# Per-sequence adapters in a two-layer network: from four adapters per tile to a plan of two, with B of all blocks fetched by four transfers

**Profile.** The page is one execution under the profiler, slowest core; times in us unless marked ns, Lnnn a source line. Parts: engine busy times, 40 slices in busy tenths (PEclk is TensorE's granted clock), DMA queues, the critical chain, the costliest instruction groups (busy, mean ns, idle before and its releaser), DMA issues.

```text
span 1066.7 us, 18815 instructions
## 1 busy us (share of the span) xinstructions
PE 1047.6 (98%) x5888; PEld 947.4 (89%) x5888; DVE 497.7 (47%) x1130; ACT 222.5 (21%) x299; POOL 148.4 (14%) x268
## 2 busy tenths in 40 slices
PE   7999999799999999999999999999999999999997
PEld 5888888699999999999999999999999999999997
DVE  5777745544444444444444444444444444444433
ACT  4433422211111111111111111111111111111111
POOL 2110001111111111111111111111111111111110
PEclk9999999899999999999999999999999999999999
DMA  8788768666666667766666666666666766667663
GB/s 275 251 297 307 253 212 267 189 195 204 204 204 200 191 189 202 203 199 191 196 194 199 192 192 187 194 193 192 196 188 200 203 193 187 191 194 203 194 169 82
DMA packets 117951, 217.86 MB, mean 204 GB/s; under 512 B 21025, under 2 KB 75810, under 8 KB 117538
## 3 DMA queue, kind: packets, MB, share of 16 engines
q1 hardware_dynamic: 77250, 124.73, 39.4%
q10 hardware_dynamic: 25632, 46.15, 14.5%
q0 software_dynamic: 15040, 46.61, 13.7%
HBM read 157.52 MB, written 59.90 MB: 204 GB/s over the span
## 4 chain that ended last, share of the span: by engine, by line
PE 94%; DMA 2%; DVE 1%; ACTq 1%; issue 0%; ACT 0%; SPq 0%; DVEq 0%; POOL 0%
PE acc L929 25%; PE rot L839 8%; PE rot L840 8%; PE rot L841 8%; PE acc L839 7%; PE acc L841 7%; PE acc L840 7%; PE aux L839 4%; PE aux L840 4%; PE aux L841 4%; PE rot L904 3%; PE rot L920 2%; PE rot L919 2%; PE aux L919 1%; PE aux L920 1%; PE acc L920 1%
## 5 line engine op out<-in xcount | busy, mean ns | idle before, releaser
L929 PE MATMUL acc<-wd,z_hi 128*128 128x288 f32 x1364 | 237.0, 296 | 0.0
L929 PEld LDWEIGHTS acc<-wd,z_hi 128*128 128x128 f32 x1364 | 200.2, 189 | 0.1
L929 PE MATMUL acc<-wd,z_lo 128*128 128x288 f32 x682 | 145.8, 295 | 0.0
L839 PE MATMUL rot<-wg_hi,xs_hi 128*128 128x384 f32 (+2 forms) x384 | 142.5, 371 | 0.9 <-ACT s_sb L511 0.9
L841 PE MATMUL rot<-wg_hi,xs_lo 128*128 128x384 f32 (+2 forms) x384 | 141.9, 370 | 0.0
L840 PE MATMUL rot<-wg_lo,xs_hi 128*128 128x384 f32 (+2 forms) x384 | 141.9, 369 | 0.0
L929 PEld LDWEIGHTS acc<-wd,z_lo 128*128 128x128 f32 x682 | 110.0, 189 | 0.0
L765 DVE TENSOR_TENSOR s_sb<-s_sb,acc 128x512 f32<-128x512 f32 (+2 forms) x48 | 30.3, 631 | 168.7 <-PE acc L920 168.7
L765 DVE TENSOR_TENSOR s_sb<-s_sb,rot 128x384 f32<-128x384 f32 (+2 forms) x48 | 30.3, 632 | 167.9 <-PE rot L920 167.2
L482 ACT CAST xs_hi<-xt_in 128x512 fp32r<-128x512 f32 x31 | 19.2, 621 | 313.2 <-issue 286.8
L396 POOL DMA_DIRECT2D xt_scratch<-yx x32 | 18.0, 562 | 465.0 <-DVE yx L656 465.0
(11 more groups left out here) (157 smaller groups left out, 1721.9 us busy)
## 6 DMA issues: line engine op xcount, KB each, us to landing
adn_sb<-adn_scratch SPq DMA_DIRECT2D x128, 176.0 KB, 3.8
act_scratch<-y ACTq DMA_DIRECT2D x31, 704.0 KB, 3.9
z<-act_scratch ACTq DMA_DIRECT2D x124, 176.0 KB, 4.5
a_sb<-a_scratch SPq DMA_DIRECT2D x128, 128.0 KB, 4.6
b_sb<-b_scratch SPq DMA_DIRECT2D x128, 128.0 KB, 3.0
b_sb<-b_scratch SPq DMA_DIRECT2D x128, 120.0 KB, 2.4
b_sb<-b_scratch SPq DMA_DIRECT2D x128, 96.0 KB, 2.2
x_scratch<-y_out SPq DMA_DIRECT2D x8, 1024.0 KB, 5.3
```

What stands on the lines that cost most here:

```text
L839: nc.tensor.matmul(out, wh, xh, start=first, stop=False, skip_group_check=True)
L929: mm = nc.tensor.matmul(banks[h], part[:, f], wd[:, w, h * DH:(h + 1) * DH], start=(f == 0 and part is z_hi and w == 0), stop=False, skip_ ...
```

**Timings so far.**

- median of 3 runs: 1069.2 us (1067.06 to 1071.24)
- profiled execution: 1068.29 us, span 1066.7 us
- TensorE busy (matmuls): 1047.6 us, 98% of the span
- VectorE, ScalarE, GpSimd busy: 497.7, 222.5, 148.4 us
- chain that ended last: TensorE 94%, DMA 2%
- DMA: 217.86 MB, mean 204 GB/s
- longest waits of TensorE: 5.9 us (for `st`, in tile 1), 5.4 us (at the start)
- first A matmul of tile 0, of tile 2: at 163.2 us, at 210.9 us
- granted clock, 175 to 210 us: 0.90 of full speed; 1.00 in every stretch before it

**Reference program.**

```python
def lora_add(base, inp, A, B):
    Ab = A[layer_idx][lora_indices]
    Bb = B[layer_idx][lora_indices]
    t = jnp.einsum('bri,bni->bnr', Ab, inp)
    return base + jnp.einsum('bor,bnr->bno', Bb, t) * SCALE
gate = lora_add(jnp.einsum('bnh,fh->bnf', x, W_gate), x, A_gate, B_gate)
up = lora_add(jnp.einsum('bnh,fh->bnf', x, W_up), x, A_up, B_up)
act = jax.nn.silu(gate) * up
down = lora_add(jnp.einsum('bnf,hf->bnh', act, W_down), act, A_down, B_down)
...
x = x + _L0_cond_ref(x, itok_B_0_7, L0_cond_W, L0_cond_Wr, L0_cond_A, L0_cond_B)
x = x + _L1_cond_ref(x, L1_cond_W_gate, ..., itok_B_2_6, 0)
```

**Change tried.** The program now plans on the chip, from the adapter numbers, an order of the sequences in which a tile names at most two adapters. VectorE does this in small operations during chunks 1, 2, 3 and 5 of layer one (`plan_counts`, `plan_sums`, `plan_bins`, `plan_batches`, together about 50, not shown), with a few small transfers through DRAM. Tiles are loaded, and results stored, by four transfers each, one per sequence at its planned place; the first tile is loaded when all of layer one is stored. The two A matrices lie in 64 columns ahead of the weights and are part of the first gate product. The masked numbers of two adapters, in high and low part, fill the 128 rows of one matmul; TensorE turns them by transposes, between the halves of down. Down has 32 extra columns in place of 64. B of all three blocks is fetched by four transfers (two adapters, each twice) when the last block of the tile is summed.

```diff
+NA = 2
+AW = NA * 2 * R1
+DW = D + NA * R1
+PCH = BATCH // NCH
 DH = DW // 2
...
-            def gather_a(named):
-                for b, e in enumerate(named):
-                    sp.dma_start(a_sb[:, b].bitcast(F32), a_dram[bass.ds(e, 1)].rearrange("e p c -> (e p) c")).then_inc(a_landed, 16)
-            def gather_b(named, fb):
-                for b, e in enumerate(named):
-                    sp.dma_start(b_sb[SEQ * b:SEQ * b + SEQ, 2 * FO[fb]:2 * FO[fb] + 2 * FN[fb]].bitcast(F32),
-                                 b_dram[fb][bass.ds(e * (2 * R1), 2 * R1)]).then_inc(b_landed[fb], 16)
...
+            def gather_a(two):
+                for j, e in enumerate(two):
+                    sp.dma_start(wg[:, :, 2 * R1 * j:2 * R1 * j + 2 * R1].bitcast(F32),
+                                 a_dram[bass.ds(e, 1)].rearrange("e p (k c) -> (e p) k c", c=2 * R1)).then_inc(a_landed, 16)
+            def gather_b(two):
+                for j, e in enumerate(two):
+                    for h in range(2):
+                        at = 2 * R1 * (2 * j + h)
+                        sp.dma_start(b_sb[at:at + 2 * R1].bitcast(F32), b_dram[bass.ds(e * (2 * R1), 2 * R1)]).then_inc(b_landed, 16)
...
+            gather_bd(two)
+            gather_adn(two)
             sp.wait_ge(x1_ready, KD * NCH)
-            sp.dma_start(x1_v[:, :, (NCH - 1) * N:], y_out[:]).then_inc(x1_stored, 16)
+            store_x1(NCH - 1)
+            sp.wait_ge(xt_landed, 16 * BPT)
             for q in range(2):
                 sp.dma_start(wd_stage[q][:], wdn[:, 2 * q:2 * q + 2]).then_inc(wd_first_landed[q], 16)
...
                     sp.wait_ge(t_summed, i + 1)
-                    gather_a(named)
+                    gather_a(two)
...
-                if has(at, 1):
-                    sp.wait_ge(up_summed, NB * i + 1)
-                    gather_b(named, 0)
+                    gather_adn(earlier_two)
                 if at >= 2 and has(at, 0):
                     sp.wait_ge(out_summed, i - 1)
-                    gather_bd(before)
...
                 if has(at, 1):
-                    for fb in range(1, NB):
-                        sp.wait_ge(up_summed, NB * i + fb + 1)
-                        gather_b(named, fb)
+                    sp.wait_ge(up_summed, NB * i + 3)
+                    gather_b(two)
...
-                pool.wait_ge(xt_turned, i)
-                pool.dma_start(xt_in[:], x1_v[:, :, bass.ds(i * P, P)]).then_inc(xt_landed, 16)
+                four = batches(i)
+                after(pool, xt_turned, i)
+                for q, b in enumerate(four):
+                    pool.dma_start(xt_in[:, q].rearrange("p k t -> p (k t)"),
+                                   x1_dram[bass.ds(b, 1)].rearrange("b p c -> (b p) c")).then_inc(xt_landed, 16)
...
+            pool.wait_ge(batch_landed, 16)
+            pool.wait_ge(x1_stored, 16 * NCH)
+            load_tile(0)
             store_turned(0)
-            pool.wait_ge(x1_stored, 16 * NCH)
             nc.gpsimd.memset(y[:, 3, NF - 1, :], 0.0).then_inc(y_zeroed, 1)
...
+                                                    op0=ALU.is_equal, op1=ALU.mult))
+                plan(red(ad_col[:], work[:], AX_X, ALU.add))
+                nc.vector.tensor_copy(batch_col[:], ad_col[:]).then_inc(batch_done, 1)
+                plan(ts(m_row[:], m_row[:], float(SEQ), index[:], ALU.mult, ALU.is_gt))
+                nc.vector.tensor_scalar(own[:, :, 0], m_row[:], LORA_SCALE, None, ALU.mult).then_inc(own_done, 1)
+                nc.vector.tensor_scalar(own[:, :, 1], m_row[:], -LORA_SCALE, LORA_SCALE, ALU.mult, ALU.add).then_inc(own_done, 1)
...
+            PLAN = {1: plan_counts, 2: plan_sums, 3: plan_bins, 5: plan_batches}
...
-                else:
-                    tile_lo(0, 0)
...
+            tile_lo(0, 0)
+            dve.wait_ge(own_done, 2)
...
+            def own_t(i, s):
 
                 dve.wait_ge(t_summed, i + 1)
-                nc.vector.tensor_tensor(t_own[:], t_ps.rearrange("p (b c) -> p b c", b=BPT),
-                                        own[:].unsqueeze(2).to_broadcast([P, BPT, 4 * R1]), ALU.mult).then_inc(t_masked, 1)
+                mine = own[:, bass.ds(i, 1)].rearrange("p i a -> p (i a)")
...
+                                        mine.unsqueeze(2).to_broadcast([P, NA, 2 * R1]), ALU.mult).then_inc(t_masked, 1)
                 dve.wait_ge(t_masked, i + 1)
-                nc.vector.tensor_reduce(t_sum[:].rearrange("p g r -> p (g r)"),
-                                        t_own[:].rearrange("p b (h c) -> p c (b h)", h=2), AX_X, ALU.add).then_inc(t_reduced, 1)
...
+                for a in range(NA):
+                    twice = t_own[:, a].unsqueeze(3).to_broadcast([P, 2, R1, 2])
+                    nc.vector.tensor_copy(t_rep[:, :, a, 0], twice).then_inc(t_hi_done, 1)
+                dve.wait_ge(t_hi_done, NA * (i + 1))
+                for a in range(NA):
+                    twice = t_own[:, a].unsqueeze(3).to_broadcast([P, 2, R1, 2])
+                    lo(t_rep[:, :, a, 1], twice, t_rep[:, :, a, 0], t_lo_done)
+            def take_t(i):
                 dve.wait_ge(t_turned, i + 1)
-                after(dve, up_summed, NB * i)
-                nc.vector.tensor_copy(st[:, 0], t_diag[:]).then_inc(t_hi_done, 1)
-                dve.wait_ge(t_hi_done, i + 1)
...
-            def turn_td(i, banks):
...
-                dve.wait_ge(td_reduced, i + 1)
-                for b in range(BPT):
-                    rows = slice(SEQ * b, SEQ * b + SEQ)
...
+                nc.vector.tensor_copy(sd[:], turned_ps[:, 2 * P:3 * P]).then_inc(sd_done, 1)
...
             def slot(i, s, at):
                 if has(at, 0):
-                    turn_t(i)
+                    own_t(i, s)
                 if has(at, 1):
                     tile_lo(i + 1, 1 - s)
+                if has(at, 0):
+                    take_t(i)
...
                 if at >= 2:
-                    turn_td(i - 2, last_ps if at == NT + 1 else down_ps)
+                    own_td(i - 2, last_ps if at == NT + 1 else down_ps)
...
-            def low_rank(i, s):
-                pe.wait_ge(a_landed, 64 * i + 64)
-                pe.wait_ge(xs_lo_done, i + 1)
-                after(pe, t_masked, i)
+            def base(i, s, fb, g):
+                at = AW + 2 * FO[fb] + g * FN[fb]
+                first = 0 if fb == 0 and g == 0 else at
+                cols = slice(first, at + FN[fb])
...
-                    ranks = a_sb[:, :, 4 * R1 * k:4 * R1 * (k + 1)]
-                    for part in range(2):
-                        mm = nc.tensor.matmul(t_ps, xs[s][part][:, k], ranks, start=(k == 0 and part == 0),
-                                              stop=(k == KD - 1 and part == 1), skip_group_check=True)
-                mm.then_inc(t_summed, 1)
-            def wide(i, s, fb, g, summed):
...
+            def rank_part(i, s, fb, g, summed):
...
                 if fb == 0 and g == 0:
-                    pe.wait_ge(t_lo_done, i + 1)
-                if g == 0:
-                    pe.wait_ge(b_landed[fb], 64 * i + 64)
-                nc.tensor.matmul(bank, st[:, 0, g], b_sb[:, cols], start=False, stop=False, skip_group_check=True)
...
-            def down(i, banks):
-                pe.wait_ge(adn_copied, i + 1)
-                pe.wait_ge(z_lo_done, i + 1)
-                for f in range(NF):
+                    pe.wait_ge(b_landed, 64 * i + 64)
+                nc.tensor.matmul((gate_ps, up_ps)[g][(s + fb) % 2][:, first:first + FN[fb]], st[:, g], b_sb[:, at:at + FN[fb]],
+                                 start=False, stop=True, skip_group_check=True).then_inc(summed, 1)
+            def turn_t(i):
+                pe.wait_ge(t_lo_done, NA * (i + 1))
+                for g in range(2):
+                    mm = nc.tensor.transpose(turned_ps[:, g * P:g * P + P],
...
+                mm.then_inc(t_turned, 1)
+            def turn_td(i):
...
+                if f1 == NF:
+                    mm.then_inc(down_summed, 1)
 
             def last_down(f0, f1, h):
 
 
             def low_rank_out(i, banks, bd, landed, need):
                 pe.wait_ge(landed, need)
...
+                                 skip_group_check=True).then_inc(out_summed, 1)
 
             def slot(i, s, at):
                 if has(at, 0):
-                    low_rank(i, s)
+                    pe.wait_ge(a_landed, 16 * NA * (i + 1))
+                    pe.wait_ge(xs_lo_done, i + 1)
+                    after(pe, silu_done, NB * i - 1)
+                    base(i, s, 0, 0).then_inc(t_summed, 1)
+                    after(pe, h1_done, NB * i - 1)
+                    base(i, s, 0, 1)
                 if 2 <= at <= NT:
                     if at == 2:
                         pe.wait_ge(wd_lo_done, 6)
                     after(pe, out_added, 2 * (i - 2))
-                    down(i - 2, down_ps)
+                    down(i - 2, 0, NF // 2)
                 if has(at, 0):
-                    for fb in range(NB):
```

(235 more changed lines are left out.)

183 lines of the change are left out of this document (101 added, 82 removed).

**Outcome.** The kernel now needs 5.0% more time.

The kernel became slower: 1121.9 us median against 1068.8 us, a ratio of 1.0495 (95% interval 1.046 to 1.0531). The forecast was 1016 us, faster.

The account below looks back on a forecast made before the run. TensorE, busy for 98% of the span, was taken as the limit. From 1069 us, 66 for fewer columns came off, 7 for the front and 6 for slot order were added: 1016 us; no range given, strongest rival about 1100 us.

Parts of the forecast that it names:

- strongest rival: In every slot, B holds the store of y up by 6 us, 3 us shows, about 1100 us; no chance given.
- 0.2 us a slot: Allowance in each slot for the new order and y's store sharing queues with 1.4 MB of B; 6 us in all.
- the front: Before the steady slots: tile 0 waits longer, planning adds time, part comes back; tile 2 starts about 7 us later.
- the matmuls: TensorE in each tile: 5,600 columns fewer, three transposes more, net 2.2 us a tile, 66 us over 30 slots.
- VectorE's planning steps: At the front, planning on VectorE costs 3 us.
- Tile 0 waits for the last store, its own load, cast and subtraction: At the front, tile 0 starts at about 177 us instead of 163.2 us, 14 us later.
- Tiles 0 and 1: At the front, these tiles spent 48 us; with waits they need 38, giving back part of tile 0's 14 us.

**Why the prediction was wrong.**

**The main cause.** `st` holds the masked adapter numbers, turned by TensorE and taken by VectorE; the B product waits for it. With the whole of B, 1.4 MB, fetched at the end of a slot, the store of y (the activations, on their way to DRAM to be turned) that is issued 1.4 us later takes 9.3 us instead of 3.9 us to land. ScalarE casts the next tile behind that store, VectorE turns the tile behind the cast, and the change put the taking of `st` behind that. So TensorE waits for `st` in 31 of 32 tiles: 79.4 us in all, in one slot for instance 2.48 us. With `st` taken ahead of that turning, and every transfer issued at the same place as in the change, the kernel took 1028.1 us instead of 1121.9. With B fetched by block again, and VectorE's order left, it took 1032.1 us, and the store 4.1 us. Both halves are needed for the loss in the slots: the crowded store, and `st` behind it. The other suspect for the slow store, A landing in pieces of 128 bytes, was cleared: with A fetched later the store still took 9.2 us and the kernel 1112.4 us.

**The step that failed.** The prediction saw this chain and put it on record as its strongest rival: "if B holds the store of y up by 6 us", 3 us of it would show in each slot. It nevertheless allowed 0.2 us a slot. By its own rows `st` could come 3 us later (9.7 against 12.8 us into the slot), and it took B's 0.9 MB more to cost less than that. The store landed 5.4 us later, and TensorE reached the wait 13.2 us into the slot (at 519.53 us, of a slot that began at 506.30). By the same working the term should have been 5.4 less 3, or 2.4 us a slot; measured against the kernel with `st` ahead a slot lost 3.0 us (28.38 less 25.37), the clock behind the wait included. So the mechanism was seen and its size was wrong: 0.2 us against 3.0 us a slot, 6 us against some 87 us over the 29 slots. Nothing measured stood behind the 0.2. Of the 106 us between the forecast and the result this term is 81; the front, below, is 30, and some 5 came back elsewhere.

The store is on ScalarE's queue and B on SyncE's, and still the store went from 3.9 to 9.3 us: the two queues were not two paths. The Trainium skill says so ("DMA: Bandwidth & Descriptors", section "Issuing engines are not separate DMA queues"): transfers from ScalarE, SyncE and GpSimd end up on the same 16 engines and interleave. The trace agrees. The same page of the Trainium skill (section "Specifications") wants 512 bytes or more for line rate, which made A's small pieces a fair suspect; here they mattered little to the store (9.2 us with A moved).

**What was right: the matmuls.** The prediction took 5,600 columns off a tile at 0.45 ns, added three transposes at 0.11 us, and had 2.2 us a slot. Where the wait is gone (`st` taken ahead) the slot takes 25.37 us against 27.70 before: 2.33 us less. Over the 29 slots compared, that is 68 us.

**The second miss: the front.** The prediction had tile 2 start 7 us later. Its first matmul came 37.9 us later (248.8 against 210.9 us), and the store of tile 1, up to which the parts are counted here, 36.7 us later. By parts:
- VectorE's planning steps: 3 us forecast. The gates of chunk 4 are turned at 102.6 us instead of 99.2, 3.4 us later. 0.7 us of that is there at chunk 0, before any planning; 2.7 us come in the chunks with planning. Right.
- Chunk 5 waits 7.9 us for x, and its matmuls run at a lower clock after it: layer one is then 13.7 us late, so some 10 us were not forecast. SyncE stood waiting for the plan's small stores and so issued the load of x late. With that wait of SyncE moved one chunk later, tile 0 started about 4 us earlier, so this is only part of it. What the rest is stays open: the load, issued 10.3 us earlier, landed only 3.5 us earlier.
- Tile 0 waits for the last store, its own load, cast and subtraction: 14 us forecast, and TensorE waits 14.8 us. Right in sum, in part by luck: the forecast took 5.6 us for one load; now GpSimd needs 5.2 us from the store's landing to the last of four issues (183.2 to 188.4 us), which the prediction did not have, and that last load 2.1 us.
- Tiles 0 and 1: some 10 us were to come back. From the first matmul of tile 0 to the store of tile 1 it took 57.3 us, against 49.5 before. They wait 5.7 and 9.6 us for `st`. With `st` ahead the stretch took 47.2 us: 10 of the 18 us missed are the main cause again; waits of 5.7 us and a lower granted clock (0.94 and 0.84 in its two halves) are in what is left.

The front alone, if nothing waited in the slots, would have left the kernel faster: with `st` ahead it is 4% faster than before, though its store of tile 1 still comes 26 us later.

**What to carry to other kernels.**

When transfers are gathered into fewer and larger ones at one moment, list what else is in flight there and which waits hang on it, however small and on whatever queue; then compare the slack of each with the bytes added, in microseconds from rows. An engine that works in order carries a late transfer into everything behind it, so put what the bottleneck waits for ahead of what only the next round needs: here moving one call was worth 94 us.

**What the runs showed of the hardware.**

A wait costs TensorE more than itself. In the kernel after, windows around one wait (us; busy time of the engines, granted clock, DMA share, GB/s):

```profile
566.00:576.00 10.00, 9.16 (x72) 8.94 (x70) 0.25 (x1) 0.62 (x1) 0.03 (x1) 1.00 0.99 267
576.00:579.00 3.00, 1.49 (x6) 1.31 (x7) 2.31 (x7) 0.66 (x2) 0.57 (x1) 0.95 0.58 141
579.00:583.00 4.00, 4.00 (x13) 3.10 (x12) 0.87 (x3) 2.14 (x3) 1.77 (x4) 0.61 0.21 78
583.00:594.00 11.00, 11.00 (x54) 9.54 (x53) 5.09 (x9) 0.90 (x2) 3.16 (x7) 1.00 0.35 97
```

```profile
577.51 0.44 PE L1089 MATMUL aux<-b_sb,st 128*128 128x384 f32 x1 [2.35 <-DVE st L907]
...
579.47 0.63 PE L1017 MATMUL rot<-wg,xs_lo 128*128 128x512 f32 x1
579.90 0.63 PE L1015 MATMUL rot<-wg,xs_hi 128*128 128x512 f32 x1
```

After a wait of 2.35 us the granted clock was 0.61 over 4 us, and 512 columns took 0.43 us a step instead of 0.23, the 1.2 GHz level in place of 2.4. Not every wait of that length brought it: behind a wait of 2.48 us in another slot the steps stayed at 0.23 and the granted clock at 1.00. With `st` taken ahead the kernel gained 94 us, more than the 79.4 us of waits, and the granted clock from 400 to 900 us was 1.00 instead of 0.98.

The other surprise is in layer one: issuing the 1 MB load of x 10 us earlier made it take 18.65 us instead of 11.79. In that stretch an earlier issue bought little; what held the load there was not tried.
